# Packing an adjacency matrix with the matrix as moving data instead of as weights

### Which function is being tuned?

```python
for layer in (L0, L1, L2, L3):
    h = jnp.maximum(_layernorm(x, axis=-1), 0.0)
    x = x + layer(h, adj, W, a)

Wh = h @ W                                    # inside a layer
e = (Wh @ a1)[:, None] + (Wh @ a2)[None, :]
e = jnp.where(e >= 0, e, ALPHA * e)
scores = jnp.where(adj > 0, e, NEG_BIG)
attention = jax.nn.softmax(scores, axis=1)
return attention @ Wh                         # L1 to L3 end in an elu
```

### What does the change do?

For groups 1 to 15 of layer 0, `packer` (128 x 32) becomes the weights and the matrix the moving data. Each of the four row blocks q of a group has 32 columns of TensorE and writes 32 partitions of PSUM, 256 matrix columns at a time. The words then lie with matrix columns along the free dimension; ScalarE copies them to the next chunk's place in `bits` (for the last chunk, to `adj_int`), and a DMA that SyncE issues ahead of the sixth piece of each chunk transposes them to their own place. VectorE waits for that DMA where it waited for the copy. Group 0 is left as it was.

```diff
--- before.py
+++ after.py
@@ -155,6 +155,11 @@
 def ahead(v, c):
 
     return (v, c + LEAD) if c + LEAD < CHUNKS else (v + 1, c + LEAD - CHUNKS)
+
+
+def packed_at(v, c):
+
+    return ahead(v, c - 1) if c > 0 else (v, LEAD - 1)
 
 
 def build(nc, x, adj, ws, avs, out):
@@ -260,6 +265,15 @@
         projected = ps_wh[:, :, 0:2 * (F + 2)].rearrange("p a (b f) -> p a b f", b=2)
         mask_words = flat(mask).bitcast(U16).rearrange("p (a b k w) -> p a b k w", a=2, b=JC, k=PLANES)
 
+        def bits_of(v, c):
+            return bits[:, v, c * JC:(c + 1) * JC, :]
+
+        def words_by_columns(v, c):
+
+            if (v, c) == (LAST, CHUNKS - 1):
+                return flat(adj_int).bitcast(U16)[:, 0:W]
+            return (bits_of(v, c + 1) if c + 1 < CHUNKS else bits_of(v + 1, 0)).rearrange("p t w -> p (t w)")
+
 
         adj_bytes = flat(adj_pairs).bitcast(U8).rearrange("p (r c o) -> p r c o", c=PT * P, o=2)
 
@@ -316,6 +330,8 @@
         adj_binary = sem("adj_binary")
         adj_packed = sem("adj_packed")
         bits_ready = sem("bits_ready")
+        words_ready = sem("words_ready")
+        words_turned = sem("words_turned")
         degree_ready = sem("degree_ready")
         degree_out = sem("degree_out")
         degree_in = sem("degree_in")
@@ -468,8 +484,19 @@
                 need(sp, q_ready, (k * GROUPS + v - 1) * KT)
                 sp.dma_start(rrow[:, v % 2, :], rows_by_group[k, v].partition_broadcast(P)).then_inc(row_in[v % 2], 16)
 
+            def turn_words(v, c):
+
+                n = (v - 1) * CHUNKS + c
+                sp.wait_ge(words_ready, n + 1)
+                need(sp, words_turned, 16 * n)
+                sp.dma_start_transpose(bits_of(v, c).rearrange("p (n q) w -> p n (q w)", q=BLOCKS),
+                                       words_by_columns(v, c)).then_inc(words_turned, 16)
+
             def transfers_and_pieces(g, before):
                 for i in range(PIECES):
+                    v, c = packed_at(g.value, i // QP)
+                    if i % QP == 5 and 0 < v <= LAST:
+                        turn_words(v, c)
                     if g.value < LAST and i == 12:
                         if before is None:
                             store_r(0)
@@ -755,8 +782,10 @@
                 return last
 
             def unpack(g, c):
-                if g.layer == 0:
-                    dve.wait_ge(bits_ready, g.value * CHUNKS + (c + 1))
+                if g.layer == 0 and g.value == 0:
+                    dve.wait_ge(bits_ready, c + 1)
+                elif g.layer == 0:
+                    dve.wait_ge(words_turned, 16 * ((g.value - 1) * CHUNKS + (c + 1)))
                 planes(bits[:, g.value, c * JC:(c + 1) * JC, :], c % 2).then_inc(mask_ready, 1)
 
             def chunk(g, c, between):
@@ -1146,9 +1175,20 @@
             def pack(v, c):
                 if v == 0 and c == 0:
                     pe.wait_ge(consts_ready, CONSTS)
-                need(pe, bits_ready, v * CHUNKS + c)
+                need(pe, bits_ready, min(v * CHUNKS + c, CHUNKS))
+                need(pe, words_ready, (v - 1) * CHUNKS + c)
                 for i in range(0, QP, 2):
                     pe.wait_ge(adj_binary, v * PIECES + (c * QP + i + 2))
+                    if v > 0:
+
+                        tiles = adj_pairs[:, i % BIN_RING // 2, :].rearrange("p (u q j) -> p q u j", q=BLOCKS, j=P)
+                        for q4 in range(BLOCKS):
+                            to = ps_pack[q4 * WORDS:(q4 + 1) * WORDS, i // BLOCKS * 2 * P:(i // BLOCKS + 1) * 2 * P]
+                            last = nc.tensor.matmul(to.rearrange("p (u j) -> p u j", u=2), packer[:, i % BLOCKS // 2, :],
+                                                    tiles[:, q4, :, :], start=(i == 0), stop=(i == QP - 2),
+                                                    skip_group_check=True)
+                        last.then_inc(adj_packed, 2)
+                        continue
                     for t in range(PT):
                         at = (i // BLOCKS * PT + t) * WORDS
                         last = nc.tensor.matmul(ps_pack[:, at:at + WORDS],
@@ -1345,6 +1385,10 @@
 
             def words(v, c):
                 act.wait_ge(adj_packed, v * PIECES + (c + 1) * QP)
+                if v > 0:
+                    nc.scalar.activation(words_by_columns(v, c), ps_pack[:, :], ACT.Copy, scale=2.0 ** 24)\
+                        .then_inc(words_ready, 1)
+                    return
                 nc.scalar.activation(bits[:, v, c * JC:(c + 1) * JC, :],
                                      ps_pack[:, :].rearrange("p (t n) -> p t n", t=JC), ACT.Copy,
                                      scale=2.0 ** 24).then_inc(bits_ready, 1)
@@ -1562,7 +1606,7 @@
                         while due and due[0][0] <= i:
                             due.pop(0)[1]()
                         if i % QP == 1:
-                            v, c = ahead(g.value, i // QP - 1) if i > 1 else (g.value, LEAD - 1)
+                            v, c = packed_at(g.value, i // QP)
                             if v <= LAST:
                                 words(v, c)
                         v, c = ahead(g.value, i // QP)
```

### What does the profiler show before the change?

One profiled execution on the slowest core, in us unless ns is written; L12 is line 12 of the kernel. 1 busy time (PEld: TensorE's weight loads), 2 busy tenths in 40 slices (PEclk: granted clock), 3 DMA queues, 4 the chain that ended last, 5 costly groups with the idle time before them and its releaser, 6 DMA issues.

```text
span 3882.4 us, 83778 instructions
## 1 busy us (share of the span) xinstructions
PE 3819.8 (98%) x35555; PEld 3810.9 (98%) x35555; DVE 3570.3 (92%) x7790; ACT 1187.1 (31%) x2492; POOL 17.0 (0%) x107
## 2 busy tenths in 40 slices
PE   7999999999999999999999999999997999999999
PEld 6999999999999999999999999999997999999999
DVE  7888989888899999999999999999997999999998
ACT  6766767676631111111133121121122000000000
POOL 1000000000000000000000000000000000000000
PEclk9999999999999999999999999999998999999999
DMA  7888888888401200000002000000000000000000
GB/s 236 294 289 284 286 282 287 286 279 284 146 18 23 18 20 20 18 20 20 15 15 67 18 20 20 18 20 20 18 17 12 17 12 15 17 12 18 15 18 9
DMA packets 207144, 340.05 MB, mean 88 GB/s; under 512 B 56624, under 2 KB 131504, under 8 KB 206768
## 3 DMA queue, kind: packets, MB, share of 16 engines
q1 hardware_dynamic: 205040, 334.41, 27.3%
q10 hardware_dynamic: 1728, 0.27, 0.0%
HBM read 305.57 MB, written 21.20 MB: 84 GB/s over the span
## 4 chain that ended last, share of the span: by engine, by line
PE 95%; ACT 2%; DVE 2%; DMA 1%; issue 0%; ACTq 0%; SPq 0%; DVEq 0%
PE acc L1240 92%; PE ps_pack L1154 1%; PE ps_wh L1258 1%; ACT vals L1436 1%; DVE q L780 1%; ACT adj_pairs L1341 0%; DMA vals<-in_x_dram 0%; PE ps_wh L1252 0%; DVE mask L753 0%; PE acc L1222 0%; DMA adj_int<-in_adj_dram 0%; PE ps_bc L1198 0%; DMA adj_int<-adj_int 0%; PE acc L1177 0%; ACT xnew L1448 0%
## 5 line engine op out<-in xcount | busy, mean ns | idle before, releaser
L1240 PE MATMUL acc<-vals,q 128*128 128x129 f32 (+1 forms) x32576 | 3671.9, 275 | 5.2 <-DVE q L780 5.1
L1240 PEld LDWEIGHTS acc<-vals,q 128*128 128x128 f32 x32576 | 3653.9, 192 | 6.9 <-issue 5.2
L780 DVE SCALAR_TENSOR_TENSOR q<-rrow,R,mask 128x512 f32<-128x512 f32 x3968 | 2825.7, 745 | 172.0 <-PE acc L1240 28.7
L1341 ACT ACTIVATE adj_pairs<-adj_int,threshold 128x1024 uint8<-128x1024 int32 x512 | 585.3, 1146 | 243.9 <-PE ps_pack L1154 143.1
L753 DVE TENSOR_SCALAR mask<-bits 128x512 uint16<-128x512 uint16 x2048 | 435.9, 285 | 7.4 <-DMA rrow<-rows 4.2
L1448 ACT ACTIVATE xnew<-acc,rec 128x128 f32<-128x128 f32 x244 | 69.3, 366 | 854.6 <-DVE rec L818 760.5
L1455 ACT ACTIVATE e<-xnew 128x512 f32<-128x512 f32 x47 | 29.7, 631 | 405.5 <-DVE xnew L849 317.2
L1468 ACT ACTIVATE e<-xnew,nm,rs 128x128 f32<-128x128 f32 x193 | 79.4, 481 | 214.2 <-DVE nm L625 214.2
L1515 ACT ACTIVATE wh<-ps_wh 128x512 f32<-128x512 f32 x48 | 28.7, 598 | 339.9 <-PE ps_wh L1258 339.8
L1463 ACT ACTIVATE sd<-ve 128x4 f32<-128x4 f32 (+1 forms) x49 | 9.9, 202 | 365.6 <-DVE ve L606 365.5
L849 DVE SCALAR_TENSOR_TENSOR xnew<-mean,none,xnew 128x128 f32<-128x128 f32 x188 | 64.9, 345 | 51.2 <-ACT xnew L1448 51.2
(11 more groups left out here) (228 smaller groups left out, 743.9 us busy)
## 6 DMA issues: line engine op xcount, KB each, us to landing
adj_int<-in_adj_dram SPq DMA_DIRECT2D x512, 512.0 KB, 4.9
rrow<-rows SPq DMA_DIRECT2D x60, 256.0 KB, 3.3
x_between_layers<-xnew SPq DMA_DIRECT2D x32, 256.0 KB, 3.4
xin<-x_between_layers SPq DMA_DIRECT2D x32, 256.0 KB, 2.8
xin<-in_x_dram SPq DMA_DIRECT2D x16, 256.0 KB, 5.2
wh_of_layer<-wh SPq DMA_DIRECT2D x1, 4096.0 KB, 16.7
x_of_layer<-xnew SPq DMA_DIRECT2D x16, 256.0 KB, 2.3
xin<-x_of_layer SPq DMA_DIRECT2D x16, 256.0 KB, 2.8
```

Source lines behind the costliest of these rows:

```text
L780: nc.vector.scalar_tensor_tensor(q[:, j % RING, :], row, column(R_, t), mask[:, c % 2, j, :], ALU.max, ALU.mult).then_inc(q_ready, 1)
L1240: last = nc.tensor.matmul(to, q[:, j % RING, b * P:(b + 1) * P], vals[:, t, 0:width(g.layer)], start=first, stop=(t == KT - 1 or g.two and ...
L1341: nc.scalar.activation(adj_bytes[:, n % BIN_RING // 2, :, n % 2], adj_int[:, n % ADJ_RING, :], ACT.Sign, bias=threshold[:, 0:1], accum_out ...
```

### How fast was the old version?

| | |
|---|---|
| median of three runs | 3884.77 us |
| profiled execution | 3884.23 us, span 3882.4 us |
| TensorE busy | 3819.8 us (98%) |
| VectorE busy | 3570.3 us (92%) |
| ScalarE busy | 1187.1 us (31%) |
| share of TensorE in the chain that ended last | 95%, of it the sums (L1240) 92%, the packs (L1154) 1% |
| pack matmuls (L1154) | 2048, with 128 weight columns and 32 moving columns |
| conversions of pieces (L1341) | 512, 1146 ns each |
| word copies (L1348) | 64, 575 ns each |
| loads of pieces | 512 KB each, 4.9 us from issue to landing (median) |
| transpositions by DMA (layers 1 and 2) | 30, 3.1 us from issue to landing (median) |

### Did it help?

Change in run time: -0.15%.

The changed kernel takes 3877.87 us (median of 20 runs, 3876.32 to 3881.85) beside 3884.12 us for the kernel before in the same comparison (20 runs, 3883.0 to 3885.66): a ratio of 0.9985, 95% interval 0.9978 to 0.9991, so 6.25 us less. Its spread is 5.5 us, twice that of before. The profiled execution took 3880.81 us, in the upper part of that spread, with a span of 3879.0 us.

The account below looks back on a forecast made before the run. The prediction took TensorE to bound the first layer; from 3884 us, 60 x 0.26 = 16 us saved on packs, less 2 us taken back, gave 3870 us. Its range was 3855 to 3938 us.

Parts of the forecast that it names:

- a shorter pack shortens the chunk directly: First layer: TensorE, busy 750 of 750 us, sets the 15.18 us chunk, so pack savings count unless something else takes over.
- The four quarters run side by side: New pack on TensorE: 16 matmuls run as four steps, 0.45 us of work instead of 1.79 us.
- one new matmul takes 112 ns: New pack: each matmul was taken to last as long as an fp32 one, 112 ns.
- The change of form costs 0.2 us: TensorE, changing between fp32 and new pack matmuls: some 0.2 us, making a pack 0.65 us and saving 60 x 0.26 = 16 us.
- The transposition adds 1 us of transfers to a chunk: DMA engines: the new 128 KB transposition adds about 1 us to the 13.05 us of transfers of a chunk.
- 2 us are lost to it: Whole kernel: 2 us taken back from the 16 us saving, after weighing the added transfers and ScalarE's reduced waiting time.
- Late pieces make the pack wait: ScalarE's waits for the pack, 2.91 and 1.41 us, are mostly used up by shorter chunks and later pieces, sometimes wholly.
- VectorE does not notice: VectorE unpacks about 10 us after the words are written, so it should not notice.
- quarters one after another: Strongest slower case, new pack: 16 steps, 1.79 us, 53 us more, kernel 3938 us; chance 0.29 for slower overall.
- late pieces that cost half a microsecond more than is saved at each pack: Next slower case, at each pack: stalls exceed the saving by half a microsecond, kernel about 3915 us; slower overall 0.29.
- the 14 us that were forecast: Whole kernel: the net gain, 16 us saved by 60 shorter packs less 2 us taken back.

### Why the time came out as it did

The main cause: 60 packs of the first layer became 0.14 us shorter each, 8.4 us, and about 2 us of it was lost again to stalls that come with the transposition by DMA; 6.25 us is left of 3884. The pack's work itself was nearly halved, from 0.79 to 0.44 us. But a pack is a visit of TensorE to another form of matmul between fp32 ones, and a visit to the form in quarters (four blocks of 32 columns) costs 0.31 us, one to the old form 0.09 us. Both prices were measured by doing the same pack in two visits instead of one.

- *TensorE bounds the first layer, so a shorter pack shortens the chunk directly.* Right. Chunks went from 15.18 to 15.04 us, and with the transposition left out the 58 intervals between packs became 7.96 us shorter, 0.137 us each.
- *The four quarters run side by side, and one new matmul takes 112 ns.* Right. With the 16 matmuls done twice in one visit a chunk became 0.44 us longer, 0.11 us for four of them. One after another at 112 ns each they would have taken 1.79 us. The Trainium skill, "TensorEngine Tiling (Array Packing)", section "Key Properties", says that different tiles can carry out weight loads and matmuls in parallel; the 0.44 us agree.
- *The change of form costs 0.2 us, so a pack takes 0.65 us instead of 0.91 us and saves 0.26 us.* This is the step that was wrong in size, at both ends. The 0.2 us had no row behind it. With the pack cut in two visits and no more work, a chunk became 0.31 us longer, so a new pack is 0.44 us of work and 0.30 us for the visit, 0.74 us. And the old pack was taken as 0.91 us, the stretch from its first weight load to the next fp32 matmul, beside 14.29 us for the 128 matmuls; the two make 15.20 us, more than the 15.18 us of the chunk. It lengthens a chunk by only 0.88 us over the 14.30 us of a chunk without one. The saving is 0.14 us and not 0.26, 8.4 us and not 16. The trace after shows the price at both edges of a pack: 0.21 us of idle time before the fp32 weight loads go on, and a start 0.12 us after the end of the last fp32 load where it had been 0.08 us ahead of it, 0.20 us of overlap lost. The stretch from the pack's first weight load to the next fp32 one shrank from 0.89 to 0.55 us, by 0.34 us; less that 0.20 it is the 0.14. The same section of the Trainium skill says that changing the tiling mode drains TensorE; the idle time at each return fits that, and so do the 0.09 us of a visit in the old form, which keeps the mode. What in the new form makes the price, the quarters or the 256 moving columns or the 32 weight columns, no run separates.
- *The transposition adds 1 us of transfers to a chunk, and 2 us are lost to it.* Near in size. The DMA share is 0.91 with it and 0.86 without it, 0.05 x 15.04 = 0.75 us for a chunk, and 8.4 - 6.25 leaves about 2 us by the medians (4 us in the profiled execution, which is one of the longer ones). The 1 us was half of two microseconds in which a transposition of twice the size was seen; the DMA shares of these two, 0.96 and 1.95, add to 2.9 us of all engines, whose half is 1.5. That the loss needs the transposition is shown for the first layer: without it all but 0.35 us of that 4 us is gone. It is not the transposition alone: put into the kernel before, it made one chunk 0.82 us and another 0.04 us longer where none had been disturbed. That 2 us were forecast and lost is luck, as the next step shows.
- *Late pieces make the pack wait, and VectorE does not notice.* The smaller part. In the profiled execution packs waited for pieces four times, 1.4 us in all, and in the chunk that lost most, 2.03 us, the pack's wait of 0.6 us cost nothing, as VectorE was later still: ScalarE, in order, waited 4.27 us for a piece with the copies of the last group's sums behind it, VectorE waited 5.96 us for these (3.38 us before) with the next chunk's unpacking behind that, and TensorE 1.56 us for VectorE. VectorE never waited for the transposition itself.
- *The strong ways to slower: quarters one after another, or late pieces that cost half a microsecond more than is saved at each pack.* Neither happened. The whole loss was 4 us over 58 chunks in the profiled execution, 0.07 us each.

The time lies in the range of 3855 to 3938 us because the range is wide: of the 14 us that were forecast 6.25 came, and with visits only 0.1 us dearer nothing would have been left. That the kernel came out faster at all is therefore no support for the 0.2 us.

Where the prices of a visit sit can be read from single records of the weight loads. In the kernel after, the last fp32 load begins at 526.33 us and the first of the pack at 526.64, 0.31 us later, where fp32 loads follow each other by 0.11: 0.20 us on the way in. Four steps of 0.11 us from there end at 527.08, and the next fp32 load begins at 527.19: 0.11 us on the way out. In the kernel before, the second load of a pack follows its first by 0.11 us and the others follow by 0.025, which is the 0.09 us. What TensorE does in these times stays open.

### What carries over to other kernels?

Price a change of TensorE's form by the visit, not by the matmul: here a visit to quarters cost 0.31 us with no work in it, 0.22 us more than a visit to the old form, so the faster form must save more work than that. By these prices, gathering the work of two packs into one visit would save another 0.15 us a pack, as much as the faster form itself; that is an estimate, not run. Take an insert's cost from the period of the loop with and without it; the stretch between its neighbours counts overlap as cost, and hides overlap that a new form loses. A transfer that no engine sits waiting for can still reach the critical engine: it lengthens another transfer, and two engines that work in order pass the delay on.

### What did the runs show of the hardware?

- Four quarters of TensorE take 256 fp16 columns each in about 0.11 us together, the time of one fp32 matmul instruction of 129 columns with its 128 weight columns.
- A visit to that form costs 0.31 us, and 0.21 us of it shows as idle time before the next fp32 weight load; a visit to fp16 matmuls on all columns costs 0.09 us and shows none.
- SyncE is held by a transposition longer than by a load, 1.2 us against 0.3 us, in the timeline of the kernel after. The load behind it is not issued later for that: it begins 3.42 us after the first load of the chunk's pack (at 511.60), and 3.44 us after it in the kernel before (515.15 and 511.71), which has no transposition there.

```profile
513.28 0.33 SPq L448 DMA_DIRECT2D adj_int<-in_adj_dram  x1
513.76 1.21 SPq L492 DMA_TRANSPOSE bits<-bits  x1
515.02 13.63 SPq L448 DMA_DIRECT2D adj_int<-in_adj_dram  x8
```
